# Four graph-attention layers on one core: dependent steps of a tile one slot later, score chunks sent as banks come free, 18, 12 and 18 dense tiles

### Which function is being tuned?

```python
h = jnp.maximum(_layernorm(x), 0.0)
x = x + _L0_gnn_ref(h, adj, L0_gnn_W, L0_gnn_a)
...
def _L0_gnn_ref(input, adj, W, a):                    # layer 0
    h = input @ W
    e = (h @ a1)[:, None] + (h @ a2)[None, :]
    e = jnp.where(e > 0, e, ALPHA * e)                # ALPHA = 0.2
    e = jnp.where(adj > 0, e, NEG)
    return jax.nn.elu(softmax(e, axis=1) @ h)
...
    att = jnp.where(valid, softmax(where(valid, e, NEG)), 0.0)            # layer 1, valid = adj > 0 and h.sum != 0
    attention = where(att >= THR, att, 0.0) * L[:, None]                  # L = number of valid neighbours
    return jax.nn.elu(h + attention @ h)
...
    return softmax(e + where(adj > 0, 0, -1e9)) @ emb                     # layer 2
...
    vals = jnp.max(jnp.where(mrows[:, :, None], X[None], neg), axis=1)    # layer 3, chunk by chunk
```

### What was edited?

In layers 0 and 2 it makes 18 tiles dense in place of 16; those of layer 1 stay at 12. Of a gathered tile, the steps after the scores move to later slots: probabilities from slot 0 to 1, weigh 1 to 2, aggregate 2 to 3, the exponential 2 to 4, residual 3 to 5, normalise 4 to 7, features 4 to 8, transpose 5 to 9, product 6 to 10, mark 7 to 11, the row's store 8 to 12; those of a dense tile move likewise. PE and ACT no longer take score chunks by the slot of the chunk, but three chunks (the number of PSUM banks) ahead of those that DVE has taken. The order of the steps inside a slot changes on ACT and DVE, and a finished gathered row counts from slot 5 of its unit in place of 2.

```diff
-    ND = (16, 12, 16)
+    ND = (18, 12, 18)
...
-    pace = [16 * (ND[l] + 0.85) / (last_unit_slot(l) - LATER[l] - 5) for l in range(3)]
+    pace = [16 * (ND[l] + 0.85) / (last_unit_slot(l) - LATER[l] - 4) for l in range(3)]
...
-        return k if k % SLOTS_A_UNIT in (4, 5, 0) else k + (4 - k) % SLOTS_A_UNIT
+        return k if k % SLOTS_A_UNIT in (5, 0, 1) else k + (5 - k) % SLOTS_A_UNIT
...
-    slots_of = [max(last_unit_slot(l) + 3, input_slot(l, ND[l] - 1) + 7) for l in range(3)]
+    slots_of = [max(last_unit_slot(l) + 7, input_slot(l, ND[l] - 1) + 10) for l in range(3)]
+    chunks_to = [[sum(len(chunks_in[l].get(j, ())) for j in range(k)) for k in range(slots_of[l] + 2)] for l in range(3)]
+    BANKS = 3
+    def banked(l, k):
+        last = CHUNKS * ND[l]
+        return range(min(last, chunks_to[l][k - 1] + BANKS) if k else 0, min(last, chunks_to[l][k] + BANKS))
...
+            if k % SLOTS_A_UNIT == 5 and k < last_unit_slot(l):
+                rows.append(("gathered", k // SLOTS_A_UNIT))
             if k in inputs_in[l]:
                 rows.append(("wide", inputs_in[l][k]))
-            if k % SLOTS_A_UNIT == 2 and k < last_unit_slot(l):
-                rows.append(("gathered", k // SLOTS_A_UNIT))
...
             dve.wait_ge(row_done, rows_after(1, t))
+            at_least(dve, tflag_done, t)
...
-                        done = wide_at(l, k, 1)
+                        done = wide_at(l, k, 2)
...
-                        before = row_at(l, k, 2)
+                        before = row_at(l, k, 3)
...
-                        before = row_at(l, k, 3)
+                        before = row_at(l, k, 5)
...
                 def steep(l, k):
-                    for a, c in chunks_in[l].get(k, ()):
-                        x_ = Wide(l, a)
+                    for n in banked(l, k):
+                        x_, c = Wide(l, n // CHUNKS), n % CHUNKS
...
                 def slot(l, k):
-                    for x_ in (row_at(l, k, 8), wide_at(l, k, 6)):
+                    steep(l, k)
+                    if row_at(l, k, 1):
+                        probabilities(row_at(l, k, 1))
+                    for x_ in (row_at(l, k, 4), wide_at(l, k, 1)):
+                        if x_:
+                            row_exp(x_)
+                    for x_ in (row_at(l, k, 6), wide_at(l, k, 3)):
+                        if x_:
+                            node_act_rstd(act, x_.b, x_.m)
+                    for x_ in (row_at(l, k, 9), wide_at(l, k, 6)):
+                        if x_:
+                            row_turned(x_)
+                    for x_ in (row_at(l, k, 10), wide_at(l, k, 7)):
+                        if x_:
+                            row_product(x_)
+                    for x_ in (row_at(l, k, 8), wide_at(l, k, 5)):
+                        if x_:
+                            row_features(x_)
+                    for x_ in (row_at(l, k, 12), wide_at(l, k, 9)):
                         if x_:
                             keep_row(x_)
-                    steep(l, k + 1)
-                    if row_at(l, k, 0):
-                        probabilities(row_at(l, k, 0))
...
                     exponentials(l, k)
                     if l == 1:
                         signs(l, k)
                     copies(l, k)
...
                 def hide_and_add(l, k):
-                    for a, c in chunks_in[l].get(k, ()):
-                        x_ = Wide(l, a)
+                    for n in banked(l, k):
+                        x_, c = Wide(l, n // CHUNKS), n % CHUNKS
                         n = CHUNKS * x_.d + c
                         pe.wait_ge(hidden, n + 1)
-                        at_least(pe, scored, n - 2)
+                        at_least(pe, scored, n + 1 - BANKS)
...
                 def slot(l, k):
-                    hide_and_add(l, k + 2)
-                    for x_ in (row_at(l, k, 6), wide_at(l, k, 4)):
+                    hide_and_add(l, k)
+                    for x_ in (row_at(l, k, 10), wide_at(l, k, 7)):
                         if x_:
                             row_multiply(x_)
-                    for x_ in (row_at(l, k, 5), wide_at(l, k, 3)):
+                    for x_ in (row_at(l, k, 9), wide_at(l, k, 6)):
                         if x_:
                             row_transpose(x_)
                     multiply(l, k - 1)
...
             def slot(l, k):
-                if wide_at(l, k, 0):
-                    wide_input(wide_at(l, k, 0))
                 if row_at(l, k, 0):
                     attention(row_at(l, k, 0))
                 score(l, k)
                 if l == 1:
                     threshold(l, k + 1)
-                for x_ in (row_at(l, k, 3), wide_at(l, k, 0 if l == 2 else 1)):
...
+                if row_at(l, k, 5):
+                    residual(row_at(l, k, 5), agg[:], rsum[:])
+                done = wide_at(l, k, 0)
+                if done:
+                    wide_input(done)
+                done = wide_at(l, k, 0 if l == 2 else 2)
+                if done:
+                    residual(done, acc_ps, wide_factor(done))
...
-                for x_ in (row_at(l, k, 7), wide_at(l, k, 5)):
+                for x_ in (row_at(l, k, 11), wide_at(l, k, 8)):
                     if x_:
                         mark(x_)
-                if row_at(l, k, 1):
-                    weigh(row_at(l, k, 1))
-                if row_at(l, k, 2):
-                    aggregate(row_at(l, k, 2))
-                for x_ in (row_at(l, k, 4), wide_at(l, k, 2)):
+                for x_ in (row_at(l, k, 7), wide_at(l, k, 4)):
                     if x_:
                         normalise(x_)
+                if row_at(l, k, 2):
+                    weigh(row_at(l, k, 2))
+                if row_at(l, k, 3):
+                    aggregate(row_at(l, k, 3))
```

More of the change, by code:

```diff
@@ L1073, in steep @@
                         at_least(act, w_turned, QUADS * (x_.d - 2) + c + 1)
-                        nc.scalar.activation(scores[x_.o][:, c * GRP:(c + 1) * GRP], z_ps[n % 3], ACT.Relu,
+                        nc.scalar.activation(scores[x_.o][:, c * GRP:(c + 1) * GRP], z_ps[n % BANKS], ACT.Relu,
                                              scale=1.0 / SLOPE - 1.0).then_inc(relu_ready, 1)
@@ L1105, in slot @@
                 def slot(l, k):
-                    for x_ in (row_at(l, k, 8), wide_at(l, k, 6)):
+                    steep(l, k)
[17 more added lines that the diff above has]
+                    for x_ in (row_at(l, k, 12), wide_at(l, k, 9)):
                         if x_:
                             keep_row(x_)
-                    steep(l, k + 1)
-                    if row_at(l, k, 0):
-                        probabilities(row_at(l, k, 0))
-                    for x_ in (row_at(l, k, 6), wide_at(l, k, 4)):
-                        if x_:
-                            row_product(x_)
-                    for x_ in (row_at(l, k, 5), wide_at(l, k, 3)):
-                        if x_:
-                            row_turned(x_)
                     exponentials(l, k)
@@ L1122, in slot @@
                     copies(l, k)
[L1123 to L1128, removed]
-                    for x_ in (row_at(l, k, 4), wide_at(l, k, 2)):
-                        if x_:
-                            row_features(x_)
                 for l in range(3):
@@ L1136, in _ @@
                     nc.scalar.activation(ts[:, 0, :], banks[0:T, 7, 0:P], ACT.Copy).then_inc(w_tT_sb, 1)
-                    steep(l, 0)
                     for k in range(slots_of[l]):
@@ L1205, in hide_and_add @@
                 def hide_and_add(l, k):
-                    for a, c in chunks_in[l].get(k, ()):
-                        x_ = Wide(l, a)
+                    for n in banked(l, k):
+                        x_, c = Wide(l, n // CHUNKS), n % CHUNKS
                         n = CHUNKS * x_.d + c
                         pe.wait_ge(hidden, n + 1)
-                        at_least(pe, scored, n - 2)
+                        at_least(pe, scored, n + 1 - BANKS)
                         pe.wait_ge(w_t_in, 32 * (l + 1))
-                        nc.tensor.matmul(z_ps[n % 3], hide_w[:], ring_high[:, n % 3, :], start=True, stop=False)
-                        nc.tensor.matmul(z_ps[n % 3], s_six[:, a * P:(a + 1) * P], t_six[:, c * GRP:(c + 1) * GRP],
+                        nc.tensor.matmul(z_ps[n % BANKS], hide_w[:], ring_high[:, n % 3, :], start=True, stop=False)
+                        nc.tensor.matmul(z_ps[n % BANKS], s_six[:, x_.a * P:(x_.a + 1) * P], t_six[:, c * GRP:(c + 1) * GRP],
                                          start=False, stop=True).then_inc(z_ready, 1)
@@ L1277, in _ @@
                     pe.wait_ge(w_tT_sb, l + 1)
-                    for k in range(2):
-                        hide_and_add(l, k)
                     for k in range(slots_of[l]):
@@ L1597, in score @@
                     dve.wait_ge(relu_ready, n + 1)
```

(20 more changed lines are left out.)

### What did one profiled run look like?

How to read it: one execution, slowest core, us unless ns; L and a number is a source line. 1 busy time by engine, 2 the same in 40 slices (tenths; PEclk the granted TensorE clock), 3 DMA queues, 4 the chain that set the end, 5 groups by cost and what they waited for, 6 DMA issues and landing times. The chain is left out here.

```text
span 5836.0 us, 51241 instructions
## 1 busy us (share of the span) xinstructions
PE 2351.9 (40%) x11409; PEld 1558.3 (27%) x11605; DVE 3321.4 (57%) x8620; ACT 2163.0 (37%) x4543; POOL 3550.6 (61%) x3677
## 2 busy tenths in 40 slices
PE   3333434136667762555566546667660000000000
PEld 1111111015555550344444424445440000000000
DVE  4777777557777765787888666666651121212211
ACT  5566555125555552455455334545440000000000
POOL 0000000377777776777777777777777777777776
PEclk7676666558888785667676667888885555555555
DMA  7777777153332324222232242333322222222222
GB/s 308 287 291 287 290 287 285 57 120 79 76 78 76 78 75 99 70 71 73 75 74 71 67 105 76 78 77 79 77 72 57 58 58 59 60 59 60 61 61 55
DMA packets 292751, 646.01 MB, mean 111 GB/s; under 512 B 88818, under 2 KB 214518, under 8 KB 284319
## 3 DMA queue, kind: packets, MB, share of 16 engines
q0 software_dynamic: 120064, 261.12, 18.4%
q1 hardware_dynamic: 126368, 335.60, 16.0%
q10 hardware_dynamic: 46088, 46.68, 2.3%
HBM read 569.26 MB, written 73.85 MB: 110 GB/s over the span
## 5 line engine op out<-in xcount | busy, mean ns | idle before, releaser
L868 POOL DMA_INDIRECT region<-table,region x2217 | 2161.9, 975 | 684.4 <-issue 676.8
L916 POOL DMA_INDIRECT region<-table,region x1073 | 1021.8, 952 | 328.7 <-issue 326.6
L1241 PE MATMUL banks<-region,eq_or_turned 128*128 128x128 f32 x5632 | 962.4, 327 | 336.7 <-ACT eq_or_turned L1103 270.6
L1241 PEld LDWEIGHTS banks<-region,eq_or_turned 128*128 128x128 f32 x5632 | 850.1, 232 | 482.5 <-ACT eq_or_turned L1103 424.0
L1681 DVE TENSOR_REDUCE agg<-region 128x128 f32<-128x2176 f32 (+15 forms) x64 | 265.6, 4150 | 1152.8 <-DMA region<-table,region 1152.8
L844 POOL DMA_INDIRECT sorted_records<-region,rank_u x64 | 62.1, 971 | 1122.2 <-issue 1122.2
L1103 ACT ACTIVATE eq_or_turned<-banks 128x512 f32<-128x512 f32 x704 | 413.9, 593 | 541.1 <-PE banks L1229 537.8
L1531 DVE TENSOR_REDUCE agg<-region 128x128 f32<-128x2176 f32 (+10 forms) x148 | 564.9, 3817 | 0.9
L1143 ACT ACTIVATE region<-row 128x128 f32<-128x128 f32 x64 | 19.8, 309 | 1393.7 <-DMA row<-kept 1393.6
L1229 PE MATMUL banks<-ident,region 128*128 128x128 f32 x2816 | 515.6, 320 | 43.5 <-DVE region L1622 43.4
L1598 DVE CUSTOM_DVE_ANT_0 region<-banks,region 128x512 f32<-128x512 f32 x704 | 480.9, 683 | 63.6 <-ACT region L1074 60.1
(11 more groups left out here) (182 smaller groups left out, 3313.6 us busy)
## 6 DMA issues: line engine op xcount, KB each, us to landing
region<-adj SPq DMA_DIRECT2D x64, 4096.0 KB, 12.6
region<-table,region POOLq DMA_INDIRECT x3290, 2.5
kept<-new ACTq DMA_DIRECT2D x192, 130.0 KB, 2.1
row<-kept SPq DMA_DIRECT2D x192, 130.0 KB, 2.1
codes<-row ACTq DMA_DIRECT2D x64, 256.0 KB, 5.7
region<-table SPq DMA_DIRECT2D x3, 4224.0 KB, 21.2
row<-sorted_records SPq DMA_DIRECT2D x64, 129.0 KB
region<-kept SPq DMA_DIRECT2D x100, 65.0 KB
```

The costliest lines, as they stand in the source:

```text
L868: nc.gpsimd.indirect_dma_start(gath[x_.g][:, k, :], None, table[x_.l], bass.IndirectOffsetOnAxis(idx_all[:, x_.n, k:k + 1], 0)).then_inc(g ...
L916: nc.gpsimd.indirect_dma_start(gath_last[n % 2][:, k, :], None, table[3], bass.IndirectOffsetOnAxis(idx_all[:, n, k:k + 1], 0)).then_inc(g ...
L1241: last = nc.tensor.matmul(acc_ps, w_eT[:, q % 2, j * P:(j + 1) * P], w_h[:, 4 * c + j, 0:F], start=(c == 0 and j == 0), stop=(c == QUADS - ...
```

### How long did it take before?

| what | value |
|---|---|
| median of 3 runs | 5836.36 us (5835.15 to 5845.24) |
| profiled execution, its own time | 5837.85 us |
| profiled execution, span | 5836.0 us, 51241 instructions |
| layer 0, POOL's first gather to the first of layer 1 | 1194.6 to 2222.2 us |
| layer 1, to the first gather of layer 2 | 2222.2 to 3367.1 us |
| layer 2, to the first gather of layer 3 | 3367.1 to 4388.0 us |
| layer 3, to the end | 4388.0 to 5836.0 us |

### What was predicted before the run?

POOL's back-to-back issue was taken to bound layers 0 to 2: 92 us saved gives 5744 us, plus 13 us for later slots and longer layer ends gives 5757 us, 8 times in 10 between 5738 and 5800 us.

### Faster or slower?

Run time went down by 0.66%.

The changed kernel takes 5799.35 us (median of 4 runs, 5796.87 to 5804.77) against 5836.82 us before: a ratio of 0.9934 with a 95% interval of 0.9917 to 0.9951. It is faster, by 37 us and not by the 79 us that were forecast; the time lies just inside the upper end of the forecast range (5800 us).

The account below looks back on a forecast made before the run.

Parts of the forecast that it names:

- What bounds the kernel: Layers 0 to 2: POOL sets the time, issuing indirect DMAs one after another, 1.28 us from one to the next.
- The gross sum: Layers 0 and 2: 72 POOL instructions fewer, 72 x 1.28 = 92 us, giving 5744 us if POOL stays back to back.
- That DVE and PE have room: Layer 0: DVE at about 740 and PE at 755 of 982 us both still fit with the added dense tiles.
- The price of the later slots: POOL waits at scatters where DVE's mark comes late; with longer layer ends, less fewer waits inside slots: 13 us.
- The other side: Each of 144 gathered rows' scatters holds POOL 0.9 us, 130 us in all: 5874 us; chance of slower 0.06.

### Why 37 us came and not 79

The kernel became faster because POOL has 72 indirect DMAs fewer to issue. It became only 37 us faster, mainly because POOL now stands 37 us longer ahead of its scatters, for which the forecast had put 13 us, and beside that 14 us longer ahead of its gathers of codes, for which it had nothing. (A scatter writes a finished row of 128 nodes to the next layer's table; a gather of codes fetches the packed adjacency of a dense tile; a unit, of six slots, is the stretch of an engine's order that belongs to one gathered tile; a tile's capacity is the number of its gathers; the mark is DVE's last step on a row of layer 0.)

**What bounds the kernel: right.** The forecast said that POOL, which issues its indirect DMAs one after another about 1.28 us apart, sets the time of layers 0 to 2. The change took 76 gathers from it, and POOL's time on gathers of table rows, with the idle time ahead of them, fell by 94.6 us.

The Trainium skill, "Perfetto Trace Analysis", section "DMA Instruction — SWDGE (GPSIMD)", says that the profiled end of a DMA issued from GpSimd is the end of descriptor generation and not the arrival of the data. The trace agrees: the gathers of layer 3 show 0.95 us on POOL, their data land a median of 2.6 us after issue.

**The gross sum: right.** 76 gathers less and 4 code gathers more, 72 x 1.28 = 92 us. When scatters and gathers of codes were moved six gathers later in POOL's order, with all the slots and all the dense tiles of the change kept, the kernel took 5750.8 us, 85 us less than before.

**That DVE and PE have room: right.** The forecast was 740 us of DVE work in layer 0 and 755 us of PE work. The trace has 740 us and, with 68 of 4225 matmul records missing, 721 us, in 1014 us; in the kernel with both places moved, whose trace has all 4225, PE worked for 739 us. What they lack is not time but the right moment.

**The price of the later slots: the step that failed.** The forecast named the mechanism, that a gathered row's mark would fall in the last slot of a unit while its scatter stands in POOL's order just behind the next unit's gathers, so that POOL waits wherever DVE is late. It put 13 us on that together with slightly longer layer ends, less what fewer waits inside a slot would give back, and gave no sum for the 13. Measured, idle time ahead of scatters rose by 36.7 us: 31.0 us in the middle of layers 0 and 1, where there had been none, and 5.7 us at the ends of the layers. This is the main cause of the shortfall: 24 of the 42 us that lie between 79 and 37. Moving only the scatter of a gathered row, 6 gathers later, brought the time from 5799.4 to 5764.6 us; the rest of the change without the additional dense tiles cost 31 us on its own (5867.9 us against 5836.5 of the kernel before, measured beside it). The mechanism was right in layer 0, where nine scatters waited for the mark, 19.3 us. In layer 1 there is no mark: seven scatters waited, 11.7 us, for a product on ACT that also moved to a later slot.

What the forecast had to go by was DVE's slack, added up over a layer: waits for gathered rows of 150 to 193 us, 3 to 4 us a unit. But large and small tiles alternate in POOL's order. In one stretch of layer 0, DVE works on a tile of capacity 18 for 17.8 us while POOL issues the next 12 gathers in about 15 us; ahead of the larger tile DVE had idled for 10 us. So DVE's slack stands in the wrong place: in layers 0 and 1 of the changed kernel it idled 303 us ahead of the larger tiles and 90 us ahead of the smaller ones, and it came to 23 of the 49 smaller tiles with less than 0.5 us of idle time, whatever it idled on average. Before the change such lateness was there as well (21 of 50), and free, since the mark came early in the unit, in this stretch 2.8 us into it. That the alternation makes the lateness is read from the traces; a kernel with the tiles in another order was not tried.

**A wait that the forecast did not have.** A gather of codes waits until DVE has masked the last chunk of the dense tile whose buffer it takes. Its place in POOL's order is computed from the slots, and with 18 dense tiles DVE gets there later than that place assumes: POOL's hold rose from 10.9 to 24.7 us, 14 more of the 42 us. With the new slots and the old 16 tiles the hold was 4.6 us. The forecast had no term for it, though it stood at 10.9 us before the change. Moving these gathers 6 gathers later, with the scatters moved already, saved another 14 us. With the old slots and 18 tiles the hold was 43.6 us, so the rest of the change does win something here, about 19 us, but it loses 33 us ahead of scatters: the kernel before with nothing but 18, 12 and 18 dense tiles took 5781.3 us, 18 us less than the whole change. How much of those 19 us is due to sending chunks as banks come free, and how much to the new slots, was not separated.

**The other side.** The strongest way to a slower kernel was given as 0.9 us of waiting for each of the 144 gathered rows. POOL waited at 16 of them in the middle of layers, by at most 4.1 us, and at none of the 46 in layer 2. It is the right mechanism, at a quarter of that size: 31 us and not 130.

### What carries over to other kernels?

An engine that executes in a fixed order and sets the time should meet each wait only after it has been satisfied, in the worst unit and not on average. When a producer's step is moved later, move the consumer's place in the bounding engine's order by as much. Slack that is added up over a stage says little where work items of different size alternate; compare the producer's time for one item with the bounding engine's time for the next. And when a change has two parts, time them apart: here the number of dense tiles alone gave 55 us, and the rescheduling around it took 18 us back.

### What did the runs show of the hardware?

POOL spends a steady 0.95 us on each gather of 128 rows in layer 3 (952 ns on average over 1073), and 0.30 us pass before the next. In layers 0 to 2 the median is 952 ns too, but the mean is 976 ns (975 in the kernel before), with single ones up to 1482 ns (1486 before). What lengthens these was not tried.
